# Self-attention of a decoder layer: both heads' latent queries in one PSUM bank, both rotary parts in the other, copied first, and zero rows in the keys' low weights

### What is the reference?

```python
def _L0_attn_ref(x, wq_down, wq_nope, wq_rope, wkv_down, wv_up, wk_nope, wk_rope, wo):
    q_latent = x @ wq_down                    # rank 192
    kv_latent = x @ wkv_down                  # rank 64
    q_c = (q_latent @ wq_nope).reshape(b, t, H, DN)
    q_r = (q_latent @ wq_rope).reshape(b, t, H, DR)
    v = (kv_latent @ wv_up).reshape(b, t, H, D)
    k_c = (kv_latent @ wk_nope).reshape(b, t, H, DN)
    k_r = (kv_latent @ wk_rope).reshape(b, t, H, DR)
    q_r = apply_rope(q_r, cos, sin)
    k_r = apply_rope(k_r, cos, sin)
    q = jnp.concatenate([q_c, q_r], axis=-1)
    k = jnp.concatenate([k_c, k_r], axis=-1)
    scores = jnp.einsum('bthd,bshd->bhts', q, k) * scale
    ...
    probs = jax.nn.softmax(scores, axis=-1)
    out = jnp.einsum('bhts,bshd->bthd', probs, v).reshape(b, t, H * D)
    return out @ wo

x = x + _L0_attn_ref(_layernorm(x), ...)
x = x + _L0_xattn_ref(_layernorm(x), ctx_2048, ...)
x = x + _L0_ffn_ref(_layernorm(x), ...)
```

### What was edited?

The weights' columns are laid out anew, so that one bank (qa_ps) gets the latent parts of both heads of a unit and the other (qr_ps) the rotary parts. PE projects the rotary bank first. ScalarE copies that whole bank to q_raw in one instruction of 128 partitions in place of two of 64, then the key bank, and then the two latent halves; what waited for both halves of q_raw waits for its one copy. The low part of the keys' rotary weights gets 64 more rows, all zero, so that its matmul reads 128 rows and not 64.

```diff
--- before.py
+++ after.py
@@ -1049,7 +1049,7 @@
         wout_hi = sb("wout_hi", [P, PAIRS, D], F32R)
         wout_lo = sb("wout_lo", [P, PAIRS, D], F32R)
         wkr_hi = sb("wkr_hi", [P, HEADS * ROPE], F32R)
-        wkr_lo = sb("wkr_lo", [KV_RANK, HEADS * ROPE], F32R)
+        wkr_lo = sb("wkr_lo", [P, HEADS * ROPE], F32R)
         wkv_hi = sb("wkv_hi", [P, KD, P], F32R)
         wkv_lo = sb("wkv_lo", [P, KD, P], F32R)
         cos = sb("cos", [P, POS])
@@ -1151,7 +1151,7 @@
                 sp.dma_start(wkn[:], wk_nope_t).then_inc(nope_in, 16)
                 sp.dma_start(wqd[:], wq_down_t).then_inc(rank_in, 16)
                 for a in range(2):
-                    sp.dma_start(unit_cols(rank_w[:, a, :])[:, :, 1:3, :], wq_rope[:, a].rearrange("r (s t c) -> r s t c", t=2, c=ROPE)).then_inc(rank_in, 16)
+                    sp.dma_start(unit_cols(rank_w[:, a, :])[:, :, 2:4, :], wq_rope[:, a].rearrange("r (s t c) -> r s t c", t=2, c=ROPE)).then_inc(rank_in, 16)
                 for g in (1, 2):
                     load_x(g)
                 for half in (slice(0, KV_RANK), slice(KV_RANK, P)):
@@ -1204,7 +1204,7 @@
                 for n in range(4):
                     a, c = n // 2, n % 2
                     for t in range(2):
-                        act.activation(unit_cols(rank_w[:, a, :])[:, 4 * c:4 * c + 4, 3 * t, :], pb[n][0:RANK_HALF, :].rearrange("r (s t c) -> r s t c", t=2, c=KV_RANK)[:, :, t, :],
+                        act.activation(unit_cols(rank_w[:, a, :])[:, 4 * c:4 * c + 4, t, :], pb[n][0:RANK_HALF, :].rearrange("r (s t c) -> r s t c", t=2, c=KV_RANK)[:, :, t, :],
                                        ACT.Copy).then_inc(absorbed_out, 1)
                 for n in range(8):
                     act.wait_ge(wq_done, n + 1)
@@ -1261,7 +1261,8 @@
                     dve.tensor_tensor(wq_lo[:, n // 4, part], pb[n][:], wq_hi[:, n // 4, part].bitcast(F32), ALU.subtract).then_inc(wq_lo_done, 1)
                 dve.wait_ge(small_hi_done, 2)
                 dve.tensor_copy(mask[:].rearrange("p (b t) -> p b t", t=POS), mask_in[:].unsqueeze(1).broadcast_to([P, NB, POS]))
-                dve.tensor_tensor(wkr_lo[:], wkr[0:KV_RANK, :], wkr_hi[0:KV_RANK, :].bitcast(F32), ALU.subtract)
+                dve.tensor_tensor(wkr_lo[0:KV_RANK, :], wkr[0:KV_RANK, :], wkr_hi[0:KV_RANK, :].bitcast(F32), ALU.subtract)
+                dve.tensor_scalar(wkr_lo[KV_RANK:, :], wkr[KV_RANK:, :], 0.0, None, ALU.mult)
                 dve.tensor_tensor(wkv_lo[:].rearrange("p k m -> p (k m)"), wkv[:], wkv_hi[:].rearrange("p k m -> p (k m)").bitcast(F32), ALU.subtract)
                 later_x = slice(JT, TOKENS // P)
                 x_next(dve.tensor_scalar(x_var[:, later_x], x_mean_var[:, later_x, 1], EPS, None, ALU.add))
@@ -1411,7 +1412,7 @@
 
                 at.group("xn_ready", u)
                 at.halves("qa_ready", u + TURN_X - PROJECT)
-                at.halves("q_raw_ready", u + TURN_X - PROJECT)
+                at.unit("q_raw_ready", u + TURN_X - PROJECT)
                 for k, dst in enumerate((qa_ps, qr_ps)):
                     for j in range(JT):
                         mm = pe.transpose(dst[:, j * P:(j + 1) * P], xn[:, j, k * P:(k + 1) * P], ident[:])
@@ -1422,7 +1423,7 @@
                 i = u // PAIRS % 2
                 at.group("xt_lo_ready", u)
                 at.halves("qa_ready", u + LATENT - PROJECT)
-                at.halves("q_raw_ready", u + LATENT - PROJECT)
+                at.unit("q_raw_ready", u + LATENT - PROJECT)
                 for k in range(KD):
                     mm = split_mm(qa_ps[:], wkv_hi[:, k, :], wkv_lo[:, k, :], xt_hi[i][:, k, :], xt_lo[i][:, k, :], k == 0, k == KD - 1)
                 mm.then_inc(S["kvt_ps_ready"], 1)
@@ -1447,8 +1448,8 @@
                     at.group("kvtok_ready", ahead - LATENT)
                 else:
                     at.halves("qa_ready", u - 1)
-                    at.halves("q_raw_ready", u - 1)
-                for dst, col, done in ((qa_ps, 2 * s * P, "qa_ps_ready"), (qr_ps, (2 * s + 1) * P, "qr_ps_ready")):
+                    at.unit("q_raw_ready", u - 1)
+                for dst, col, done in ((qr_ps, (2 * s + 1) * P, "qr_ps_ready"), (qa_ps, 2 * s * P, "qa_ps_ready")):
                     for k in range(KD):
                         c = slice(col, col + P)
                         mm = split_mm(dst[:], wq_hi[:, k, c], wq_lo[:, k, c], xt_hi[i][:, k, :], xt_lo[i][:, k, :], k == 0, k == KD - 1)
@@ -1456,7 +1457,7 @@
                 at.unit("k_raw_ready", u - 1)
                 c = slice(s * P, (s + 1) * P)
                 pe.matmul(kr_ps[:], wkr_hi[:, c], kvt_both[i][:], start=True, stop=False)
-                pe.matmul(kr_ps[:], wkr_lo[:, c], kvt_both[i][0:KV_RANK, :], start=False, stop=True).then_inc(S["kr_ps_ready"], 1)
+                pe.matmul(kr_ps[:], wkr_lo[:, c], kvt_both[i][:], start=False, stop=True).then_inc(S["kr_ps_ready"], 1)
 
             def scores(at, u):
                 i = u // PAIRS % 2
@@ -1550,12 +1551,13 @@
                 act.activation(kv_tok[i][:], qr_ps[:, 0:JT * KV_RANK], ACT.Copy).then_inc(S["kvtok_ready"], 1)
 
             def project(at, u):
-                for h, (ps, ready) in enumerate(((qa_ps, "qa_ps_ready"), (qr_ps, "qr_ps_ready"))):
-                    at.unit(ready, u)
-                    act.activation(q_raw[u % 2][ROTARY_ROWS[h], :], ps[ROTARY_ROWS[h], :], ACT.Copy).then_inc(S["q_raw_ready"], 1)
-                    act.activation(q_both[u % 2][LATENT_ROWS[h], h, :], ps[LATENT_ROWS[h], :], ACT.Copy).then_inc(S["qa_ready"], 1)
+                at.unit("qr_ps_ready", u)
+                act.activation(q_raw[u % 2][:], qr_ps[:], ACT.Copy).then_inc(S["q_raw_ready"], 1)
                 at.unit("kr_ps_ready", u)
                 act.activation(k_raw[u % 2][:], kr_ps[:], ACT.Copy).then_inc(S["k_raw_ready"], 1)
+                at.unit("qa_ps_ready", u)
+                for h, r in enumerate(LATENT_ROWS):
+                    act.activation(q_both[u % 2][r, h, :], qa_ps[r, :], ACT.Copy).then_inc(S["qa_ready"], 1)
 
             def exps(at, u):
                 at.unit("shift_ready", u)
@@ -1605,7 +1607,7 @@
             def cosines(at, u):
                 for raw, r_ready, c_out, c_ready, used in ((q_raw, "q_raw_ready", q_cos, "q_cos_ready", "q_ready"),
                                                            (k_raw, "k_raw_ready", k_cos, "k_cos_ready", "k_ready")):
-                    (at.halves if raw is q_raw else at.unit)(r_ready, u)
+                    at.unit(r_ready, u)
                     at.halves(used, u - 1)
                     pool.tensor_tensor(by_seq(c_out[:]), by_seq(raw[u % 2][:]), per_pos(cos), ALU.mult).then_inc(S[c_ready], 1)
 
@@ -1644,7 +1646,7 @@
             swap = [i ^ 1 for i in range(32)]
 
             def rotate(at, u):
-                at.halves("q_raw_ready", u)
+                at.unit("q_raw_ready", u)
                 hold(dve)
                 dve.stream_shuffle(q_turn[u % 2][:], q_raw[u % 2][:], swap).then_inc(S["q_shuffled"], 1)
                 at.unit("k_raw_ready", u)
@@ -1696,7 +1698,7 @@
     wq_nope_t = inp["L0_attn_wq_nope"].reshape(Q_RANK, H, NOPE).transpose(2, 1, 0).reshape(NOPE, H * Q_RANK)
     wk_nope_t = inp["L0_attn_wk_nope"].reshape(KV_RANK, H, NOPE).transpose(2, 1, 0).reshape(NOPE, H * KV_RANK)
     wq_down_t = inp["L0_attn_wq_down"].T.reshape(2, R, D).transpose(1, 0, 2).reshape(R, 2 * D)
-    wq_rope = inp["L0_attn_wq_rope"].reshape(2, R, H * ROPE).transpose(1, 0, 2)
+    wq_rope = inp["L0_attn_wq_rope"].reshape(2, R, PAIRS, 2, ROPE)[:, :, :, ::-1].reshape(2, R, H * ROPE).transpose(1, 0, 2)
     wkv = inp["L0_attn_wkv_down"].reshape(KD, P, KV_RANK).transpose(1, 0, 2)
     wkv = np.concatenate([wkv, wkv], 2).reshape(P, KD * P)
 
```

### What does the profiler show before the change?

One profiled execution on the slowest core, in us unless ns is written; L12 is line 12 of the kernel. 1 busy time (PEld: TensorE's weight loads), 2 busy tenths in 40 slices (PEclk: granted clock), 3 DMA queues, 4 the chain that ended last, 5 costly groups with the idle time before them and its releaser, 6 DMA issues. The chain is left out here.

```text
span 1945.3 us, 50687 instructions
## 1 busy us (share of the span) xinstructions
PE 1582.4 (81%) x15118; PEld 1253.8 (64%) x15182; DVE 1416.5 (73%) x5230; ACT 1149.4 (59%) x3208; POOL 1114.7 (57%) x1696
## 2 busy tenths in 40 slices
PE   5789889888889858888888888866777489999980
PEld 3567777777777745555555555534655379999980
DVE  3578897887888837777777777747776477777764
ACT  2477777877877626676766677643333245555550
POOL 0366666666665616666666666645666346676660
PEclk9799999999999869999999999977888789999995
DMA  9100101101010010110111001014665657777768
GB/s 248 49 13 12 34 13 42 38 12 35 21 36 23 12 60 18 33 32 23 31 32 32 22 32 32 30 55 154 201 195 185 200 90 117 120 119 117 116 100 349
DMA packets 113055, 149.98 MB, mean 77 GB/s; under 512 B 12796, under 2 KB 99324, under 8 KB 112220
## 3 DMA queue, kind: packets, MB, share of 16 engines
q1 hardware_dynamic: 82204, 99.45, 17.2%
q0 software_dynamic: 28416, 40.46, 11.7%
q10 hardware_dynamic: 2304, 8.39, 1.1%
HBM read 84.14 MB, written 68.30 MB: 78 GB/s over the span
## 5 line engine op out<-in xcount | busy, mean ns | idle before, releaser
L2070 POOL TENSOR_SCALAR_AFFINE_SELECT probs<-probs 128x254 f32<-128x254 f32 (+1 forms) x1024 | 325.7, 355 | 224.7 <-ACT probs L2028 222.4
L2136 DVE CUSTOM_DVE_ANT_0 banded<-s_q,band_sb 128x192 f32<-128x192 f32 x1024 | 304.6, 353 | 116.3 <-PE s_q L1914 116.2
L877 POOL DMA_INDIRECT sum<-ring,pair_at x144 | 224.6, 1560 | 140.9 <-issue 75.0
L2028 ACT ACTIVATE probs<-s_k 128x384 f32<-128x384 f32 x512 | 223.1, 488 | 66.6 <-PE s_k L1919 57.9
L1564 ACT ACTIVATE prob<-s_ps,shift 128x64 f32<-128x64 f32 x512 | 152.8, 324 | 137.2 <-DVE shift L1665 137.2
L1603 POOL TENSOR_TENSOR prob_n<-prob,row_sum 128x512 f32<-128x512 f32 x64 | 67.0, 1046 | 196.5 <-DVE row_sum L1670 196.5
L1914 PE MATMUL s_q<-qk 32*128 32x192 f32 x1024 | 121.0, 313 | 68.3 <-DVE q L2142 49.1
L1914 PEld LDWEIGHTS s_q<-qk 32*128 32x128 f32 x1024 | 78.6, 186 | 137.2 <-DVE row_max L2136 85.7
L2024 ACT ACTIVATE qk<-qk_ps,one_row_sb 128x512 fp32r<-128x512 f32 x128 | 88.0, 688 | 88.9 <-PE qk_ps L1876 88.9
L1659 DVE TENSOR_TENSOR q_both<-q_cos,q_turn 64x512 f32<-64x512 f32 x128 | 130.9, 1023 | 11.5 <-POOL q_turn L1615 5.8
L1610 POOL TENSOR_TENSOR q_cos<-q_raw,cos 128x512 f32<-128x512 f32 x64 | 82.5, 1290 | 82.4 <-ACT q_raw L1555 81.0
(11 more groups left out here) (295 smaller groups left out, 5353.7 us busy)
## 6 DMA issues: line engine op xcount, KB each, us to landing
ring<-pair_rows SPq DMA_DIRECT2D x144, 132.5 KB
x_in<-x SPq DMA_DIRECT2D x16, 512.0 KB, 4.3
half<-sum SPq DMA_DIRECT2D x12, 512.0 KB, 15.7
half<-sum ACTq DMA_DIRECT2D x12, 512.0 KB, 16.2
w_stage<-w_experts SPq DMA_DIRECT2D x16, 352.0 KB, 5.1
x_res<-x SPq DMA_DIRECT2D x8, 512.0 KB, 3.9
x<-x_sb SPq DMA_DIRECT2D x8, 512.0 KB, 3.1
xn<-xn_sb SPq DMA_DIRECT2D x8, 512.0 KB, 2.9
```

The lines of the kernel that those rows point to most:

```text
L877: pool.indirect_dma_start(sums[u % SUMS], bass.IndirectOffsetOnAxis(ap=pair_at[:, u % UNITS:u % UNITS + 1], axis=0), y[u % RING], None, co ...
L2028: act.activation(probs[u % 2][:, h, :], st_ps[h % 2][:, 0:2 * WINDOW], ACT.Exp, scale=X_SCALE).then_inc(S["prob_ready"], 1)
L2070: last = pool.affine_select(part, part, [[0, 2], [step, count]], ALU.is_ge, zero, base=least, channel_multiplier=-step)
L2136: last = dve.tensor_tensor_reduce(banded[h % 2][:, c], s_ps[h % 2][:, c], mask_in[:, c], scale=1.0, scalar=MASKED, op0=ALU.add, op1=ALU.ma ...
```

### How long did it take before?

| | value |
|---|---|
| median of 3 runs | 1949.6 us (1944.76 to 1951.57) |
| the profiled execution | 1947.0 us, its span 1945.3 us |
| mean granted TensorE clock | 0.931 |
| busy share of the span: PE, PEld, DVE, ACT, POOL | 81%, 64%, 73%, 59%, 57% |
| 150 to 600 us, inside the self-attention: units | 47 (q_cos multiplications) |
| 500 to 600 us: PE, DVE, ACT, POOL busy | 89.27, 86.82, 75.62, 63.13 us of 100 |
| 500 to 600 us: granted clock | 0.98 |

### What happened to the run time?

Faster: a run takes 0.51% less time than it did.

| | before | after |
|---|---|---|
| median | 1948.84 us (4 runs, 1944.76 to 1951.57) | 1936.28 us (4 runs, 1934.84 to 1938.25) |
| ratio to the kernel before | | 0.9949, 95% interval 0.9928 to 0.997 |
| span of the profiled execution | 1945.3 us | 1936.6 us |
| ScalarE busy | 1149.4 us | 1102.9 us |
| first to last start of prob_n (64 units) | 90.31 to 684.96 us | 89.49 to 672.71 us |

The kernel became faster by 12.6 us of the medians. The two profiled executions lie 8.7 us apart in their spans. In them the distance from the first to the last prob_n shrank by 11.4 us and the time ahead of the first by 0.8 us, while what follows the last prob_n took 1263.9 us in place of 1260.3. In the eight traces of this case that last stretch takes 1259.9 to 1265.7 us; why it varies was not looked into, and what follows is about the self-attention.

A forecast was written before the change was run, and what follows sets the result against it. The prediction took a ring of GpSimd and VectorE to bound most self-attention steps at 8.9 us. From 1949.6 it took 8 us of q_raw waits and added 1 for collisions: 1942.6 us, 8 times in 10 between 1934 and 1950.

The forecast's parts named there:

- Steady steps do not move: Steady self-attention steps: the earlier copies let VectorE shuffle earlier, but its additions need GpSimd's products; steps stay at 8.9 us.
- a ring of GpSimd and VectorE: Most self-attention steps: reciprocal, GpSimd's products, VectorE's query and key additions, next reciprocal; sets the step's end, 8.9 us.
- The price of q_raw's wait: GpSimd ahead of q_cos: idles 5.9 us in 47 units; one whole copy, first in line, gains 8 us over 64.
- one copy a unit falls away on ScalarE, but neither engine is in the ring: ScalarE and PE in the self-attention: the saved copy and PE's closed gap lie outside the ring; no gain counted.
- New collisions: VectorE's small instructions against GpSimd's in the self-attention: new collisions cost 1 us.
- zero rows: PE's weight load: spare most of 16.6 us of issue gap, 0.35 us a unit; no gain counted, PE outside the ring.

### Why was the prediction right in its direction and short in its size?

**The main cause.** The kernel became 12.6 us faster mainly because ScalarE makes four copies a unit instead of five. Two kernels on the new banks had q_raw (the rotary parts that GpSimd and VectorE wait for) complete only with the third copy: with the old alternation of halves, five copies, it took 1949.68 us, and with the latent halves ahead of one whole q_raw, four copies, 1939.27: 10.4 us for the copy saved, or 11 us, by an estimate from the intervals 5 more or less, when each is set against the kernel before in its own rounds. With four copies, to put q_raw first brought the time from 1939.27 to 1936.28, about 3 us. With five it brought next to nothing: q_raw whole and first but the key bank copied in two halves took 1948.85 us, so that the fifth copy alone gave the gain back.

That the number of copies counts is shown by these times. How it counts is read from the traces, and there it is several small things: of the 11.3 us by which the first 62 units of the profiled executions became shorter, 4.9 us lie in the two units behind each group's Newton steps, 3.9 us behind two places where PE had stood idle, and 1.6 us in one unit in which TensorE's clock fell. The next paragraphs take them in turn.

**Steady steps do not move: right, but they are not most steps.** The prediction said that in most steps a ring of GpSimd and VectorE sets the pace: the reciprocal releases prob_n, four more products follow on GpSimd, then the query and key additions on VectorE, then the next reciprocal. A steady unit took 8.90 us before and after. But before only 26 of the first 62 units took that (8.87 to 8.93 us), after 43: the gain lay in the others. VectorE's 39.0 us of waits for q_raw became 38.5 us of waits for GpSimd's q_turn. The first query addition also can't run beside GpSimd's k_turn product: the pair takes 2.41 us with it and 1.40 us without. By the Trainium skill, page "SBUF — State Buffer", section "Who interferes with whom", a VectorE instruction with two SBUF inputs contends with a GpSimd instruction that reads SBUF; the trace agrees, with these two durations.

**The price of q_raw's wait: right as to the wait, wrong as to what removes it.** The prediction took GpSimd's waits ahead of q_cos, 5.9 us in 47 units, for the gain and put it down to the one whole copy being first in line. The waits did all go (6.93 us over 62 units became 0). But with four copies and the latents copied first 4.95 us of them stayed and the kernel was still 9.6 us faster than before; with five copies and q_raw first they were 0 and nothing was gained. So the wait was one sign of the cause and not the cause. The prediction counted a gain of 7 us by that wait; that 12.6 us fell inside its stated range, 16 us wide, is owed to the width and not to the reckoning.

**The step that failed: "one copy a unit falls away on ScalarE, but neither engine is in the ring".** The prediction set this saved copy at nothing, and the runs give it 10.4 us. The sentence is true of the steady unit only. Behind a group's Newton steps ScalarE has besides its usual work a second copy of the latents (1.26 us) and the normalised output (2.08 us), and there it runs without a gap. ScalarE's timeline before, from one set of exponentials to the next:

```profile
445.58 0.32 ACT L1564 ACTIVATE prob<-s_ps,shift 128x64 f32<-128x64 f32 x1 [2.93 <-DVE shift L1665]
...
449.20 0.58 ACT L1555 ACTIVATE q_raw<-qr_ps 64x512 f32<-64x512 f32 x1
...
451.87 1.26 ACT L1545 ACTIVATE k_both<-k_both 64x512 f32<-64x512 f32 x2
453.15 2.08 ACT L1592 ACTIVATE xn_sb<-x_sb,x_shift,rstd 128x256 f32<-128x256 f32 x4
455.13 0.29 ACT L1564 ACTIVATE prob<-s_ps,shift 128x64 f32<-128x64 f32 x1
```

and after:

```profile
439.36 0.31 ACT L1566 ACTIVATE prob<-s_ps,shift 128x64 f32<-128x64 f32 x1 [3.14 <-DVE shift L1667]
...
446.14 2.08 ACT L1594 ACTIVATE xn_sb<-x_sb,x_shift,rstd 128x256 f32<-128x256 f32 x4
448.13 0.29 ACT L1566 ACTIVATE prob<-s_ps,shift 128x64 f32<-128x64 f32 x1
```

The first line of each set waits for VectorE's shift; no other line, and not the first of the next set, has an idle time ahead of it. From set to set it is 455.13 - 445.58 = 9.55 us before and 448.13 - 439.36 = 8.77 us after, and in the five other groups for which it is seen 9.55 and 8.76. The ring's own 8.90 us lie between the two: with five copies ScalarE is the slower one and hands its lag on, with four it is not. Ahead of the next unit's q_cos GpSimd shows that lag in the kernel before:

```profile
459.37 1.28 POOL L1610 TENSOR_TENSOR q_cos<-q_raw,cos 128x512 f32<-128x512 f32 x1 [0.43 <-ACT q_raw L1555]
```

The two units behind the Newton steps took 9.28 and 9.36 us before, 8.92 and 8.90 after; 4.9 us over the six groups for which both are seen. With only one of the two things undone the first of them is slow again and the second is not: 9.21 and 8.90 with four copies and the latents first, 9.35 and 8.87 with five copies and q_raw first. In this last kernel no wait for q_raw is left, but the reciprocal behind the Newton steps waits for ScalarE's exponentials, 0.23 to 0.38 us in each of six groups; in the kernel before and in the changed one it does not wait there. So the lag reaches the ring by either of two ways, and closing the one that the prediction saw does not stop it.

**What was not counted at all: units behind other delays, and PE's clock.** Twice in the kernel before PE had stood idle ahead of the scores, for 2.03 and 2.21 us, ended by nothing that the profile shows, and then ran some 4 us at the slow one of its two clocks (granted 0.5, near 1.2 GHz); the units from there on took 9.63, 9.42, 9.36, 9.14 and 9.23 us the first time. In the changed kernel only the second place has the slow clock (behind 2.23 us; at the first PE stood 1.87 us and the clock stayed at 1.00), and there the units took 9.04, 9.09, 8.90, 8.92 and 9.10 us. The two places cost before 3.9 us more than after: 1.8 us at the second, with the slow clock in both kernels, and 2.1 at the first, where copy and clock can't be told apart. And in the step in which PE turns x it first waits for ScalarE's last copy. Seven such waits between 90 and 650 us came to 11.4 us before and 10.8 after, but to 13.8 with the old alternation of halves on the new banks and 6.4 with four copies and the latents first. Once in the kernel before, PE waited 1.83 us there and fell to the slow clock. The stretches of the kernel before (us, then busy us of PE, PEld, DVE, ACT, POOL, then the granted clock, DMA share and GB/s):

```profile
581.00:583.00 2.00, 1.77 (x9) 1.77 (x10) 1.59 (x8) 1.26 (x3) 2.00 (x3) 0.55 0.00 0
583.00:585.00 2.00, 2.00 (x12) 2.00 (x12) 2.00 (x6) 1.57 (x3) 2.00 (x2) 0.60 0.00 0
585.00:587.00 2.00, 1.84 (x39) 1.68 (x38) 0.59 (x1) 0.00 (x0) 1.43 (x2) 1.00 0.02 4
```

That unit took 10.67 us; the same unit after 9.09. Three other waits there, of 1.80 to 1.84 us, left the clock at 1.00. By the Trainium skill, page "TensorE: Matmul & The Clock Gate", section "HAM oscillation — how this bites in real kernels", matmuls behind a stretch in which PE only waits can run at the slow clock; the trace agrees, with 0.55 and 0.60 behind the wait of 1.83 us.

**New collisions and zero rows: right.** The 1 us that the prediction set for new collisions of VectorE's small instructions with GpSimd's was not seen; the steady unit is 8.90 us in all eight kernels. That the zero rows, which close PE's gap of 0.35 us a unit at a weight load, would gain nothing, since PE is not in the ring, was right as to the time: the changed kernel without them took 1935.42 us, and the kernel before with them 1952.77 us, which is 0.17% more than the kernel before.

**What stays open.** How often PE falls to the slow clock in the executions that were not profiled. The varied kernels with five copies spread over 8 to 12 us in ten runs each (1944.61 to 1955.58 us with the old alternation of halves on the new banks) and those with four copies over 4 us or less, but in four runs each, and the profiled executions differ in the number of slow stretches, 4 to 32 us between 90 and 650 us. That the spread comes from them is likely and was not shown. So the part of the clock in the 10.4 us for the copy saved is not settled either: between the two profiled executions of that comparison the units differ by 7.8 us, and two units, of 10.67 and 10.79 us against 9.07 and 9.08, are 3.3 us of them. With q_raw first and the key bank in two halves about 10 of the 14.7 us that the units lost against the changed kernel lie in the steps in which PE turns x or makes the keys' latents, with 32 us at the slow clock against 12. So this kernel shows what a fifth copy costs, and only in about 4 us of it by the lag behind the Newton steps and other delays.

### What carries over to other kernels?

An engine that idles in the average step may be the slowest in a few steps of a group, where it has once-a-group work besides; add up its chain in those steps, from one set of waits to the next, before calling it off the path. A full-width copy in place of two half-width ones costs nearly the time of one of them, so banks are best laid out so that what goes to one place lies in one bank. A wait that goes away together with the time need not be its cause: put it back alone, and put back alone what else went.

### What did the runs show of the hardware?

A copy of 128 partitions by 512 out of PSUM took ScalarE 598 ns (k_raw before) to 637 ns (k_raw after; q_raw 633), and one of 64 partitions 579 to 599 ns. A matmul that reads 64 rows behind one that reads 128 had 0.35 us of gap at its weight load (16.6 us in 47). With the rows filled up by zeros the gap was 0.04 us, and the matmul itself took 388 instead of 498 ns. In the kernel before a wait of PE of 1.83 us ahead of the turning of x was followed by some 4 us at the slow clock, 0.55 and 0.60 in the two stretches behind it, and three waits of 1.80 to 1.84 us at the same place in other groups were not. In the changed kernel without the zero rows two waits of 1.40 and 1.41 us there were followed by it. So the length of that one wait does not decide it. The price was not the same either: the units took 9.17 and 9.19 us there and 10.67 us here.
